# Expert biases as one product of gate weights and biases, and another choice of fp16 experts in round one

## The diff under test

The product with ones in front of each expert's second product goes, with the buffers it reads and GpSimd's four instructions that prepare them; the waits on GpSimd's count fall from 13 to 9. Instead the gate weights are turned on TensorE (four transposes of 128x8), copied out by ScalarE, and multiplied by the fp32 biases (four products with 8 rows, 64 columns each); VectorE adds the result to the tokens. In round one the transposes stand before expert 5's second product and the bias product before expert 7's; in round two before pair 2's and pair 3's. In round one expert 2 takes the fp32 path in place of expert 6. The 16 products of zeros go to another bank.

```diff
-FULL = ((0, 1, 4, 6, 7), (0, 1, 2, 3))
+FULL = ((0, 1, 2, 4, 7), (0, 1, 2, 3))
-SUMS = 5
+SUMS = 6
 # GpSimd
-step(P.memset(t.ones[:], 1.0))
-step(P.memset(t.b2hl[:].rearrange("p a n -> p (a n)"), 0.0))
...
-for high, low, whole in ((t.w2_h[:], t.w2_l[:], c["w2_0"]), (b2_h, b2_l, c["b2"])):
-    step(P.tensor_copy(high, whole))
-    step(P.tensor_tensor(low, whole, high, ALU.subtract))
+step(P.tensor_copy(t.w2_h[:], c["w2_0"]))
+step(P.tensor_tensor(t.w2_l[:], c["w2_0"], t.w2_h[:], ALU.subtract))
 # TensorE, experts(n)
+if k == H - 3 + n:
+    pe.wait_ge(ts["wgt"], n + 1)
+    for tile in range(TILES):
+        last = tr(Q0[0:E, 128 * tile:128 * tile + 128], t.wgt[:, tile], c["ident"])
+    last.then_inc(ts["wgt_tr"], 1)
+if k == H - 1:
+    pe.wait_ge(ts["wgt_t"], n + 1)
+    for tile in range(TILES):
+        last = mm(Q0[:, D * tile:D * tile + D], t.wgt_t[:, 128 * tile:128 * tile + 128], c["b2"][:, D * n:D * n + D], start=True, stop=True)
+    last.then_inc(ts["bias"], 1)
-mm(o, t.ones[:], t.b2hl[:, n, None, k * W:(k + 1) * W].broadcast_to((33, TILES, W)), start=True, stop=False)
...
-    keep_warm(WARM_ADD, Q0)
+    keep_warm(WARM_ADD, U0)
 # ScalarE: after gelu of expert 6 in round one, after the last gelu in round two
+def weights_turned(n):
+    act.wait_ge(ts["wgt_tr"], n + 1)
+    A(t.wgt_t, Q0[0:E], cp).then_inc(ts["wgt_t"], 1)
 # VectorE: before weight(0, 7) in round one, before weight(1, 3) in round two
+def bias(n):
+    dve.wait_ge(ts["bias"], n + 1)
+    dve.wait_ge(ts["sum"], sums[0])
+    V.tensor_tensor(t.tok[:], t.tok[:], Q0[:, 0:TILES * D].rearrange("p (t n) -> p t n", t=TILES), ALU.add).then_inc(ts["sum"], 1)
+    sums[0] += 1
```

More of the change, by code:

```diff
@@ L62 @@
 TOKEN = {"rope_cos": (128, D), "rope_sin": (128, D), "mask0": (128, 128), "mask1": (128, 128), "wv1_l": (64, 128), "wo1": (64, D),
-         "gate_b": (128, E), "b1_0": (128, E), "b1_1": (128, E // 2)}
-SPLIT = {"w64": (64, W64_N), "w2_0": (128, 512), "w2_1": (128, 512), "b2": (1, 2 * E * D)}
+         "gate_b": (128, E), "b2": (E, 2 * D), "b1_0": (128, E), "b1_1": (128, E // 2)}
+SPLIT = {"w64": (64, W64_N), "w2_0": (128, 512), "w2_1": (128, 512)}
 PACKS = {"first": FIRST, "fwd": FWD, "lift": LIFT, "rows": ROWS, "rest": REST, "head": HEAD, "half": HALF, "last": LAST, "token": TOKEN, "split": SPLIT}
@@ L238, in allocate @@
     t.xs = view(GT // 2).bitcast(f16)
+    t.wgt_t = view(GT, E)
     t.stats, t.mv = view(TILES * 6).rearrange("p (t n) -> p t n", t=TILES), view(TILES * 2).rearrange("p (t n) -> p t n", t=TILES)
@@ L249, in allocate @@
     t.wvo_h, t.wvo_l = sb("wvo_h", [128, D], f16), sb("wvo_l", [128, D], f16)
-    t.b2hl = sb("b2hl", [33, 2, E * D], f16)
-    t.ones = sb("ones33", [33, 128], f16)
     return t
@@ L334, in build_program @@
         ts = {n: sem("token_" + n) for n in ("bn", "var", "dev", "rstd", "x", "tr", "xh", "xl", "qk", "rope", "q", "k", "v", "vc", "sc", "att", "ctx", "h", "lg", "lgc",
-                                             "gate_step", "shifted", "tanh", "hid", "high", "low", "y", "prod", "pair", "sum", "memset")}
+                                             "gate_step", "shifted", "tanh", "wgt", "wgt_tr", "wgt_t", "bias", "hid", "high", "low", "y", "prod", "pair", "sum", "memset")}
         stored = sem("output_stored")
@@ L403, in _ @@
                     load_modes(3, g)
-                sp.wait_ge(ts["sum"], SUMS + 2 + 2 * STREAMS)
+                sp.wait_ge(ts["sum"], SUMS + 3 + 2 * STREAMS)
                 sp.dma_start(out.rearrange("(q h) x y -> (h x) q y", h=BH), t.tok[:]).then_inc(stored, 16)
@@ L509, in _ @@
                 step(P.tensor_tensor(t.w64_l[0:64], c["w64"], t.w64_h[0:64], ALU.subtract))
-                b2_h, b2_l = (t.b2hl[k:k + 1].rearrange("p a n -> p (a n)") for k in (0, 32))
-                for high, low, whole in ((t.w2_h[:], t.w2_l[:], c["w2_0"]), (b2_h, b2_l, c["b2"])):
-                    step(P.tensor_copy(high, whole))
-                    step(P.tensor_tensor(low, whole, high, ALU.subtract))
+                step(P.tensor_copy(t.w2_h[:], c["w2_0"]))
+                step(P.tensor_tensor(t.w2_l[:], c["w2_0"], t.w2_h[:], ALU.subtract))
                 head_share(L - 1)
@@ L992, in experts @@
                             for tile in range(TILES):
-                                last = mm(o[:, tile], t.hid[:, k % HID, tokens[tile]], c[f"w2_{n}"][:, cols], start=False, stop=(tile == TILES - 1))
+                                last = mm(o[:, tile], t.hid[:, k % HID, tokens[tile]], c[f"w2_{n}"][:, cols], start=True, stop=True)
                         else:
@@ L999, in experts @@
                                 for tile in range(TILES):
-                                    last = mm(o[:, tile], a[:, k % HID, tokens[tile]], b[:, cols], start=False, stop=(tile == TILES - 1 and a is t.hid_l))
+                                    last = mm(o[:, tile], a[:, k % HID, tokens[tile]], b[:, cols], start=(a is t.hid_h and b is t.w2_h and tile == 0), stop=(a is t.hid_l and tile == TILES - 1))
                         last.then_inc(ts["y"], 1)
                 keep_warm(WARM_NORM)
-                pe.wait_ge(tw_split, 13)
+                pe.wait_ge(tw_split, 9)
                 pe.wait_ge(wvo_sb, 2)
@@ L1104, in _ @@
                         A(part, part, ACT.Relu).then_inc(head_relu, 1)
-                act.wait_ge(tw_split, 13)
+                act.wait_ge(tw_split, 9)
                 A(t.warm[:], t.warm[:], ACT.Gelu)
@@ L1118, in experts @@
                     for k in range(H):
+                        if n == 0 and k == H - 1:
+                            weights_turned(0)
                         act.wait_ge(ts["hid"], base + k + 1)
@@ L1130, in experts @@
                             A(t.prob, t.prob, ACT.Tanh, scale=0.5 / POWER).then_inc(ts["tanh"], 1)
+                    if n == 1:
+                        weights_turned(1)
                 for n in range(2):
@@ L1373, in weights @@
                     gate_step(V.reciprocal(t.row_sum, t.row_sum))
-                    gate_step(V.tensor_tensor(t.wgt, t.wgt, wide(t.row_sum), ALU.mult))
+                    V.tensor_tensor(t.wgt, t.wgt, wide(t.row_sum), ALU.mult).then_inc(ts["wgt"], 1)
+                    dve.wait_ge(ts["wgt"], n + 1)
                 products, sums = [0], [0]
@@ L1419, in _ @@
                 add(0, 6, 7)
+                bias(0)
                 weight(0, 7)
@@ L1428, in _ @@
                 for k in range(E // 2):
+                    if k == E // 2 - 1:
+                        bias(1)
                     last = weight(1, k)
@@ L1434, in _ @@
                         tiles = slice(ST * s, ST * s + ST)
-                        dve.wait_ge(ts["sum"], SUMS + STREAMS * (i - 1) + s + 1 if i else SUMS)
+                        dve.wait_ge(ts["sum"], sums[0] + STREAMS * (i - 1) + s + 1 if i else sums[0])
                         V.tensor_tensor(t.tok[:, tiles], t.tok[:, tiles], t.prod[3][:, tiles, D * i:D * i + D], ALU.add).then_inc(ts["sum"], 1)
@@ L1439, in _ @@
                     dve.wait_ge(ts["pair"], 6 + i)
-                    dve.wait_ge(ts["sum"], SUMS + 2 * STREAMS + i)
+                    dve.wait_ge(ts["sum"], sums[0] + 2 * STREAMS + i)
                     V.tensor_tensor(t.tok[:], t.tok[:], t.prod[k][:, :, 0:D], ALU.add).then_inc(ts["sum"], 1)
@@ L1495, in token_layout @@
     o["w2_1"] = f(w2.transpose(1, 2, 0, 3, 4).reshape(128, E // 2 * 128))
-    o["b2"] = f(np.concatenate([g["L0_ffn_b2"].reshape(1, -1), g["L1_ffn_b2"].reshape(1, -1)], 1))
+    o["b2"] = f(np.concatenate([g["L0_ffn_b2"], g["L1_ffn_b2"]], 1))
     return o | token_constants()
```

## The computation

```python
h = _L0_tok_ref(x, ...)                                  # four Fourier layers
h = h + _L0_attn_ref(_layernorm(h), W_Q, W_K, W_V)
h = h + _L0_ffn_ref(_layernorm(h), gate_w, gate_b, W1, b1, W2, b2)
h = h + _L1_attn_ref(_layernorm(h), Wq, Wk, Wv, Wo)
h = h + _L1_ffn_ref(_layernorm(h), router_w, w1, b1, w2, b2)

# round one, 8 experts of hidden width 128, weights of the best two of softmax
def step(acc, params):
    w1, bb1, w2, bb2, we = params
    hid = gelu(xf @ w1 + bb1)
    y = hid @ w2 + bb2
    return acc + we[:, None] * y, None

# round two, 8 experts of hidden width 64, weights of the best two made to sum to 1
for e in range(8):
    y = gelu(tokens @ w1[e] + b1[e]) @ w2[e] + b2[e]
    out = out + combine[:, e:e + 1] * y
```

## Baseline

| what | value |
|---|---|
| time, median of 3 | 244.13 us (243.12 to 244.19) |
| profiled execution, its own time | 245.18 us |
| span of its slowest core (core 5) | 243.3 us (cores 239.4 to 243.3) |
| mean granted TensorE clock of the cores | 0.974 to 0.985 |
| busy share PE / PEld / DVE / ACT / POOL | 93% / 60% / 62% / 49% / 41% |
| chain that ended last, by engine | PE 80%, DVE 9%, ACT 6%, issue 3% |

### One profiled run, no edit

The page is one execution under the profiler, slowest core; times in us unless marked ns, Lnnn a source line. Parts: engine busy times, 40 slices in busy tenths (PEclk is TensorE's granted clock), DMA queues, the critical chain, the costliest instruction groups (busy, mean ns, idle before and its releaser), DMA issues.

```text
span 243.3 us, 8750 instructions; the slowest of 8 cores (239.4 to 243.3 us)
## 1 busy us (share of the span) xinstructions
PE 225.7 (93%) x3871; PEld 146.8 (60%) x3871; DVE 151.3 (62%) x377; ACT 118.6 (49%) x235; POOL 100.5 (41%) x100
## 2 busy tenths in 40 slices
PE   8976999999999999999999999999998889999791
PEld 4656766557786565668755656975443554665461
DVE  7061647764644977465378655456976777875784
ACT  2061438871744787365387745636854404702140
POOL 6000055470095166108045620599995241721322
PEclk9997999999999999999999999999999979979999
DMA  2970004361000443300019730000000000000001
GB/s 65 290 206 3 3 1 132 132 176 46 5 3 3 129 132 100 130 5 3 3 45 314 248 133 4 3 3 3 3 3 0 3 0 0 4 0 0 0 3 22
DMA packets 3623, 14.33 MB, mean 59 GB/s; under 512 B 996, under 2 KB 1313, under 8 KB 3458
## 3 DMA queue, kind: packets, MB, share of 16 engines
q1 hardware_dynamic: 3500, 13.68, 18.0%
q10 hardware_dynamic: 86, 0.09, 0.3%
HBM read 13.64 MB, written 0.13 MB: 57 GB/s over the span
## 4 chain that ended last, share of the span: by engine, by line
PE 80%; DVE 9%; ACT 6%; issue 3%; POOL 1%; DVEq 0%
PE banks_d L776 5%; PE banks_c L776 5%; PE banks_b L776 5%; PE banks_a L776 4%; PE banks_d L571 3%; PE banks_b L571 3%; PE banks_b L828 2%; PE banks_b L695 2%; PE banks_a L695 2%; PE banks_a L795 2%; PE banks_c L795 2%; PE banks_d L795 2%; PE banks_d L695 2%; PE banks_c L695 2%; PE banks_a L993 2%
## 5 line engine op out<-in xcount | busy, mean ns | idle before, releaser
L423 POOL TENSOR_TENSOR q_full<-pack_rest,q_w_spread 128x1024 f32<-128x1024 f32 x3 | 5.8, 1926 | 40.7 <-ACT q_w_spread L1077 28.4
L443 POOL CAST gs_h<-mode_products 128x384 f16<-128x384 f32 x18 | 9.0, 502 | 24.7 <-ACT mode_products L1097 24.7
L1045 ACT ACTIVATE s_block_diagonal<-s_spectrum 32x384 f32<-32x384 f32 x24 | 12.5, 522 | 13.6 <-DVE s_spectrum L1167 9.5
L445 POOL TENSOR_TENSOR gs_l<-mode_products,gs_h 128x384 f16<-128x384 f32 x18 | 18.0, 998 | 1.4
L571 PE MATMUL banks_b<-zeros 128*128 128x512 f16 x54 | 15.6, 422 | 0.0
L1114 ACT ACTIVATE s_block_diagonal<-banks_c 64x256 f16<-64x256 f32 x8 | 2.8, 374 | 24.1 <-PE banks_c L916 24.1
L521 POOL TENSOR_TENSOR s_block_diagonal<-s_block_diagonal,minus_half 128x2 f32<-128x2 f32 x8 | 5.5, 694 | 19.2 <-DVE s_block_diagonal L1291 19.2
L1243 DVE SCALAR_TENSOR_TENSOR r_l<-banks_b,r_h 128x512 f16<-128x512 f32 x16 | 10.3, 685 | 5.1 <-ACT r_h L1087 5.1
L1243 DVE SCALAR_TENSOR_TENSOR r_l<-banks_c,r_h 128x512 f16<-128x512 f32 x16 | 10.3, 685 | 4.2 <-ACT r_h L1087 4.2
L1243 DVE SCALAR_TENSOR_TENSOR r_l<-banks_a,r_h 128x512 f16<-128x512 f32 x16 | 10.3, 684 | 3.8 <-ACT r_h L1087 3.8
L1243 DVE SCALAR_TENSOR_TENSOR r_l<-banks_d,r_h 128x512 f16<-128x512 f32 x16 | 10.3, 685 | 3.5 <-ACT r_h L1087 3.4
(11 more groups left out here) (388 smaller groups left out, 720.2 us busy)
## 6 DMA issues: line engine op xcount, KB each, us to landing
mode_weights<-in_w_modes SPq DMA_DIRECT2D x12, 768.0 KB, 5.8
mode_weights<-in_split SPq DMA_DIRECT2D x1, 2024.0 KB, 9.7
head_acc<-in_x_head SPq DMA_DIRECT2D x8, 64.0 KB, 5.1
pack_half<-in_half SPq DMA_DIRECT2D x1, 312.0 KB, 10.6
pack_token<-in_token SPq DMA_DIRECT2D x1, 298.0 KB, 6.0
pack_last<-in_last SPq DMA_DIRECT2D x1, 256.0 KB, 6.2
pack_rest<-in_rest SPq DMA_DIRECT2D x1, 201.0 KB
pack_fwd<-in_fwd SPq DMA_DIRECT2D x1, 160.0 KB, 3.1
```

Of the source, the lines that this page charges most:

```text
L423: P.tensor_tensor(t.q_full[:], c["eye"][:, None, None, :].broadcast_to((128, OP, MID, Y16)), t.a_rep[:, :, l, :, None].broadcast_to((128, ...
L443: P.tensor_copy(y_spectrum(t, 0, n), t.g_full[n % 2]).then_inc(gp_high, 1)
L445: P.tensor_tensor(y_spectrum(t, 1, n), t.g_full[n % 2], y_spectrum(t, 0, n), ALU.subtract).then_inc(gp_low, 1)
L1045: A(placed(t.s_bd[:, g], k), spread(t, g, k), cp).then_inc(bd_act, 1)
```

## Forecast, written ahead of the run

TensorE was taken to bound both expert stages; 0.2 us less in round one and 0.45 more in round two gave about 0.3 us more, 244.4 us, range 242.9 to 246.0, mostly for TensorE's granted clock.

## Measured

Run time went up by 0.96%.

The change makes the kernel slower: 246.49 us (median of 4 runs, 245.12 to 247.24) against 243.97 us for the kernel before (now the median of 4 runs), a ratio of 1.0096 with a 95% interval of 1.0059 to 1.0132. The forecast was 244.4 us, with a range up to 246.0.

What follows compares the result with a forecast made beforehand.

Steps and rivals of the forecast that it cites:

- The saving of a bias product: Round one, TensorE chain: each of eight bias products costs 0.21 us, so removing them saves 1.68 us; net 0.2 us less.
- round one's expert stage is bound by TensorE alone: Both expert stages: TensorE bounds them, the chain running through its second products, so gains or losses there move the end.
- expert 6's later low piece may take the 0.2 us back: Round one: with VectorE's extra add, expert 6's later low piece may cancel the 0.2 us net gain.
- The gain is not lost in the products of zeros: Behind round one's experts: zeros start as much earlier, transposes right behind; VectorE had the tokens 0.70 us before, keeping 0.2 us.
- Experts 2 and 6 cancel: Round one, TensorE: experts 2 and 6 swap 1.03 us against 0.46 us, with no net cost.
- the named way to a faster kernel: Both rounds: the bias product costs 0.3 us instead of 1.03, ending near 242.8 us; chance of faster 0.20.
- GpSimd's four fewer preparing instructions: GpSimd's shorter preparation lies off the chain, which gives that engine 1%.
- Round two: Round two's experts: 1.28 us of bias products go, 1.49 us come in, plus 0.25 us wait; net 0.45 us more.
- wait 0.25 us for the gate weights: Round two: two pairs of 1.09 us end at 234.72, gate weights are written at 234.88; 0.25 us wait with signal.

## Afterwards

### Why the prediction was wrong

The main cause: in the expert stage of round one TensorE stands idle for 0.67 to 1.23 us, waiting for the low fp16 piece of expert 6 that GpSimd makes, and behind that idle time its granted clock falls from 2.4 to 1.2 GHz on seven of eight cores, where it fell on two before. With five products of zeros put into that wait and nothing else altered, no core fell and the kernel took 244.01 us (1.0003 of before) instead of 246.49. With the low piece made earlier on GpSimd, so that six cores had no wait, one core fell and it took 243.96 us.

- **The saving of a bias product was mis-sized.** The forecast took 0.21 us for each of the eight products with ones that go in round one, 1.68 us, and a net gain of 0.2 behind the new transposes and bias product. From one fp32 expert to the next TensorE took 1.68 us before and 1.27 after on cores at full clock, 0.41 less: 0.21 of the product itself, and on the chain the fp32 group fell from 1.03 to 0.84 us, now that it stands right behind a product of 512 columns. With expert 6's low piece made ahead of a pair sum, six cores had no wait, and round one's products ended 10.89 us after the first hidden product against 12.06: a net gain of 1.17 us on TensorE, of which 0.36 reached round two, since GpSimd's pair sums and VectorE with its extra add (0.42 us) then set the time of the next transposes. That round one's expert stage is bound by TensorE alone, as the forecast began, no longer held.
- **The step that failed: "expert 6's later low piece may take the 0.2 us back".** The forecast priced TensorE's wait for that piece at 0.2 us at most; it was 0.67 to 1.23 us, and with the fall of the clock behind it the slowest core's round one grew by 1.67 us. A faster TensorE reaches expert 6 sooner: its first pieces start at 212.09 us on the slowest core. GpSimd keeps its pace; it ends expert 5's low piece, makes a pair sum (0.91 us), and only then expert 6's low piece, which ends at 213.78. I did not work out when each engine gets there, nor what an idle TensorE does to the clock; the clock stood in the forecast only as the width of its range.
- **"The gain is not lost in the products of zeros" failed too.** The forecast had the 16 of them start as much earlier, with the transposes right behind. At half clock the 16 of them took 5.61 us instead of 3.50 on a core at full clock, and held the transposes 1.90 us behind the finished tokens (221.04 and 222.94). Cutting them to eight is no cure: the kernel took 247.02 us; two cores then ran at half clock for nearly 10 us behind a new idle time of 1.36 us, though a third kept its clock behind the same one.
- **"Experts 2 and 6 cancel" (one goes to fp32, one to fp16 pieces) held on TensorE, not beside it.** The swap alone, in the kernel before, took 1.0043 of its time (1.0020 to 1.0066), without a half clock in round one and without a wait of TensorE: GpSimd's pair sum comes later and VectorE with it, by 0.3 us. Putting the swap back while keeping the bias change did not help either (247.24 and 245.48 us), since the wait then moved to expert 5, 0.47 us, with five cores at half clock; three products of zeros in that wait brought all eight back to a full clock in round one and the kernel to 244.72 us.
- **What was right.** The four transposes took 0.44 us and the bias product 1.03 us at full clock, so that the named way to a faster kernel, a bias product of 0.3 us, did not come about. (Its price adds up to 242.9 us, not the 242.8 given.) GpSimd's four fewer preparing instructions do not show: the last core begins round one at 204.63 us, and at 204.66 before.
- **Round two: right in sum and in what ends the wait, not in its length.** Its experts took 8.11 us instead of 7.73, 0.38 more where 0.45 was forecast. The forecast had TensorE wait 0.25 us for the gate weights, signal included; it waited 0.60 us on every core, since the two pairs in front of the transposes took 1.95 us and not 2.18, and started earlier. The timeline of TensorE on core 1:

```profile
233.16 0.60 PE L985 MATMUL banks_b<-pack_fwd,s_block_diagonal 128*8 128x128 f32 x4 [0.60 <-DVE s_block_diagonal L1389]
```

  The longer wait did no harm to the sum, because the transposes start with the gate weights however early TensorE is there: the length of the wait and that of the pairs were both off and cancel, which is luck.

The share of each: between the slowest cores of the two profiles, round one accounts for 1.67 us and round two for 0.38.

What is not settled is which idle times do harm. In the changed kernel 0.67 us left one core of five at full clock and 1.22 us none of three. With experts 2 and 6 put back, 0.47 us left three of eight; with the low piece made earlier, 0.54 us left one of two. With eight products of zeros, three of six cores went through 1.22 us without a fall before the next idle time. And the 0.60 us in round two brought down no core of eight before TensorE's work was done. Two cores fell in round one of the kernel before, where no wait in the expert stage precedes it. So the idle time in round one is shown to bring the fall about, by the runs that fill it or take it away; its length alone does not say whether a core falls.

### What to carry to other kernels

When TensorE gets faster in a stage that other engines feed, work out for each engine when it now reaches the piece that it waits for, in its own order of work; a small saving on TensorE can turn into a wait elsewhere. An idle time of half a microsecond to one microsecond between products can cost more than its length through the clock: here cores that fell behind 0.67 us lost 1.5 us in round one against the core that did not. Read the granted clock behind it on all cores, not only on one. Either move the awaited work ahead in its engine's queue, or put products of zeros into the wait; both brought this kernel back to the time of before.

### What the hardware showed beyond that

- On the chain the same fp32 group of four tiles of 64 columns took 0.84 us behind a product of 512 columns and 1.03 us behind shorter ones. With 8 rows instead of 128 it still took 1.03 us.
- Whether the wait was 0.67 or 1.22 us went with one instruction of VectorE, the last step of the gate weights. The timeline of core 4, and then of core 1, after the change:

```profile
207.88 1.15 POOL L532 TENSOR_TENSOR mode_products<-mode_weights,mode_products 128x512 f16<-128x512 f32 x1 [5.71 <-ACT mode_products L1139]
207.89 1.19 DVE L1389 TENSOR_TENSOR s_block_diagonal<-s_block_diagonal 128x32 f32<-128x32 f32 x1
...
208.05 1.22 POOL L532 TENSOR_TENSOR mode_products<-mode_weights,mode_products 128x512 f16<-128x512 f32 x1 [6.95 <-ACT mode_products L1139]
208.05 0.19 DVE L1389 TENSOR_TENSOR s_block_diagonal<-s_block_diagonal 128x32 f32<-128x32 f32 x1
```

On all eight cores the two start within 0.01 us of each other. On cores 2, 3 and 4 VectorE's instruction took 1.19 or 1.20 us, until GpSimd's low piece ended; on the other five it took 0.19, and the low piece 1.21 or 1.22 us instead of 1.15. On those three cores the first weighted experts, GpSimd's pair sum and expert 6's low piece then all came later. The Trainium skill, "SBUF — State Buffer", section "SBUF: two separate sides", says that an instruction of VectorE with two inputs in SBUF and one of GpSimd that reads SBUF contend for a shared pair of ports, and that whoever starts first holds it to the end; the trace agrees, with 1.19 against 0.19 us, though the starts lie too close together to tell which was first. No run isolates it.
